# A graph kernel on one core: another order inside TensorE's tick, and gathers released by it

## The chip, the cores and the metric

The kernel runs on one core of a Trainium2 chip. Its engines are TensorE (PE in the profile; its weight loads are the row PEld), VectorE (DVE), ScalarE (ACT), GpSimd (POOL) and SyncE (SP), and 16 DMA engines move data. Each engine works through its own instructions in order; semaphores tie them together. The metric is the device time of one execution in microseconds (us).

## The reference

Two graph layers over 6250 nodes of 128 features and 100000 edges (`src`, `dst`, sorted by `dst`), each followed by a layer norm of the sum with its input.

```python
# first layer
radial = exp(coeff * (edge_weight - offsets)**2)            # 50 per edge
h = silu(concat([x[src], x[dst], radial]) @ Wm1 + bm1)
h = silu(h @ Wm2 + bm2)
out = segment_sum(h @ Wm3 + bm3, dst)
u = silu(concat([x, out]) @ Wu1 + bu1) @ Wu2 + bu2
x = layernorm(x + silu(u @ Wi1 + bi1) @ Wi2 + bi2)
# second layer
xt = logmap0(x); xs = xt[src]
a = sigmoid(concat([xs, xt[dst], edge_attr_128]) @ att_w.T + att_b)
s = xt + segment_sum(xs * a, src) + mean(edge_attr_128, src) + mean(edge_attr_128, dst)
x = layernorm(x + proj(expmap0(s)))
```

## The kernel before

The edges are cut into 196 chunks of 512 (`M`), each of four pieces of 128 edges. The stretch that the change touches is the first half: the first layer's edges and nodes, with the second layer's preparations. In it every engine has a loop of its own (`layer_sp`, `layer_pool`, `layer_act`, `layer_dve`, `layer_pe`) over the same numbered ticks (`TICKS`). In tick t each engine does each step for the chunk `chunk(t, lag)`, that is t - lag, so that the steps of one chunk lie some ticks apart.

The path of a chunk i:

- POOL gathers the source rows of its four pieces, one indirect DMA each (L1075), into one of six buffers (`NGP`). `buffer_free` makes it wait until chunk i - 6 has left the buffer: by the first product's count `h1p` for piece 0, and for pieces 1 to 3 by a further count each, one of messages (`w`), ranks (`rk`) and second product (`h2p`).
- VectorE makes one-hot tables in tick i (L1199 to L1209), takes counts and ranks up in tick i + 2 (L1190 to L1225), and in the same tick makes the mask of L1258 (semaphore `otd`). The mask is the last step of a plain tick of VectorE; L1184, the sum by `dst` of chunk t - 8, is its first. VectorE's tick t begins with a wait for the messages and ranks of TensorE's tick t - 1 (`small_done`) and with the loading of a register (`window`).
- TensorE counts and ranks in tick i + 1 (L1309 to L1314), transposes the gathered rows (L1335) and adds the first product (L1339, which needs the mask) in tick i + 3, does the second product in tick i + 5 (L1322, L1326) and the sum of messages by `dst` in tick i + 7 (L1299, called messages here).
- ScalarE applies silu to the first product (L1108) and to the second (L1088). SyncE loads what the first product needs, held back by `h1p` and `otd`.

Node blocks follow in 25 pairs. A pair passes through five ticks: TensorE begins it (L1371 to L1375), VectorE adds (L1283), ScalarE applies silu, TensorE transposes (L1363), VectorE copies (L1275), TensorE multiplies (L1356), ScalarE applies silu, TensorE multiplies again (L1347, L1349) and VectorE adds and takes statistics (L1264 to L1270). These stages stand last in the ticks of TensorE and VectorE. VectorE waits for L1363 and L1349 in the same tick in which TensorE does them.

From tick 190 (`R0`) the rows of the second layer's scatter are made beside the last chunks: VectorE (L984 to L1002), TensorE's row sums (`rows_pe`, L1016), read by VectorE (L976), ScalarE's sums (L946, L950, semaphore `lb`). After its last gather POOL scatters these rows, four indirect DMAs a chunk (L939), each chunk after its `lb`.

The order in a tick of TensorE before is: messages, counts and ranks, row sums, second product, transposes and first product, pair stages, stages of a batch of nodes.

Of the kernel before, what the change touches and what calls it, by code (L numbers as in the profile page):

```python
# [3 lines left out]
P = 128  # L4
# [13 lines left out]
NE, NGP, NOD = 8, 6, 4  # L18
NRD, NVAL, NQW = 6, 3, 4
# [17 lines left out]
def first_piece(m):  # L37

    return DUP // P if m == M - 1 else 0
# [155 lines left out]
def gnn_kernel(nc, A, out):  # L195
# [6 lines left out]
    V, S, T, G, SP = nc.vector, nc.scalar, nc.tensor, nc.gpsimd, nc.sync  # L202
# [3 lines left out]
    with ctx:  # L206

        def sb(name, shape, dt=f32):
            return ctx.enter_context(nc.sbuf_tensor(name, shape, dt))
# [13 lines left out]
        s = {n: ctx.enter_context(nc.semaphore(n)) for n in PRO + LAYER + NODES + ROWS + REST}  # L223
        g = dict(zip(GENERAL, [s[n] for n in REST] + [s[n] for n in PRO if n in USED and n not in ("ld", "b3", "lim")]))
        banks = [ctx.enter_context(nc.psum_tensor(f"bank{i}", [P, 512], f32)) for i in range(8)]
# [10 lines left out]
        ident, iota = cst[:, 0:128], cst[:, 128:256]  # L236
# [3 lines left out]
        onesb = sb("onesb", [P, P], bf16)  # L240
# [10 lines left out]
        wm2 = sb("wm2", [P, H])  # L251
# [8 lines left out]
        bm2r = sb("bm2r", [P, 4, H], bf16)  # L260
# [438 lines left out]
        gp = [take(ra, [4, H]) for _ in range(NGP)]  # L699
        rad = [take(ra, [ME]) for _ in range(4)]  # L700
        ohd = [take(ring, [4, W]) for _ in range(NOD)]
        qw = [take(ring, [H]) for _ in range(NQW)]
# [6 lines left out]
        h1 = [take(ring, [ME]) for _ in range(2)]  # L709
# [24 lines left out]
        def chunk(t, lag):  # L734

            return t - lag if 0 <= t - lag < M else None
# [317 lines left out]
        def buffer_free(e, i, n):  # L1054

            j = i - NGP
            if j >= 0:
                e.wait_ge(s["h1p"], j + 1)
                if n > 0 and j >= 3:
                    name, v = (("w", j - 2), ("rk", j + 4), ("h2p", j))[n - 1]  # L1060
                    e.wait_ge(s[name], v)

        def layer_pool(e):
# [225 lines left out]
        def layer_pe(e):  # L1289
            settled(e)  # L1290
            for t in TICKS:
                first = True
                i = chunk(t, 7)
                if i is not None:
                    small_free(e, t)
# [2 lines left out]
                    for n in range(4):  # L1298
                        k = T.matmul(small_bank(t)[:, 0:W], val[i % NVAL][:, n, :], ohd[i % NOD][:, n, :], start=(n == 0),  # L1299
                                     stop=(n == 3), skip_group_check=True)  # L1300
                    k.then_inc(s["w"], 1)
                    first = False
                i = chunk(t, 1)
                if i is not None:
# [3 lines left out]
                    for n in range(4):  # L1308
                        T.matmul(small_bank(t)[:, 344:344 + NB], l[:, n, :], h[:, n, 0:NB], start=(first and n == 0), stop=(n == 3),  # L1309
                                 skip_group_check=True)  # L1310
                    e.wait_ge(s["rks"], 12 + NG + i + 1)
                    T.matmul(small_bank(t)[:, 128:128 + NB], ltb[:, :], hsum[i % 3][:, 0:NB], start=False, stop=True,
                             skip_group_check=True)
                    T.matmul(small_bank(t)[:, 192:192 + NB], onesb[:, :], hsum[i % 3][:, 0:NB], start=False, stop=True,  # L1314
                             skip_group_check=True).then_inc(s["rk"], 1)
                    first = False
                rows_pe(e, t - R0, first)
                i = chunk(t, 5)
                if i is not None:
                    bk = banks[(2, 6)[i % 2]]  # L1320
                    e.wait_ge(s["h2"], i - 1)
                    T.matmul(bk[:, :], onesb[:, :], bm2r[:, :, :].rearrange("p s f -> p (s f)"), start=True, stop=False,  # L1322
                             skip_group_check=True)
                    e.wait_ge(s["h1"], i + 1)
                    for n in range(4):
                        k = T.matmul(bk[:, n * P:(n + 1) * P], h1[i % 2][:, n * P:(n + 1) * P], wm2[:, :], start=False, stop=True,  # L1326
                                     skip_group_check=True)
                    k.then_inc(s["h2p"], 1)
                i = chunk(t, 3)
                if i is not None:  # L1330
                    v, bk = gp[i % NGP], banks[(1, 5)[i % 2]]
                    e.wait_ge(s["h1"], i - 1)
                    e.wait_ge(s[f"gp{i % NGP}"], 64 * (i // NGP + 1) - 16 * first_piece(i))
                    for n in range(4):
                        T.matmul(bk[:, n * P:(n + 1) * P], v[:, n, :], ident, start=(n == 0), stop=False, is_transpose=True,  # L1335
                                 skip_group_check=True)
                    e.wait_ge(s["otd"], i + 1)
                    e.wait_ge(s[f"qw{i % NQW}"], 16 * (i // NQW + 2))
                    T.matmul(bk[:, :], qw[i % NQW], rad[i % NRD], start=False, stop=True, skip_group_check=True).then_inc(  # L1339
                        s["h1p"], 1)  # L1340
                j, bl, n = pair_at(t, 4)
                if j is not None:
                    bk = banks[4]
                    tables_read(e, t)
                    e.wait_ge(s["nr"], j + 1)
                    for u in range(n):
                        T.matmul(bk[:, u * P:(u + 1) * P], onesb[:, :], bias3[:, 2, :], start=(u == 0), stop=False,  # L1347
                                 skip_group_check=True)
                        k = T.matmul(bk[:, u * P:(u + 1) * P], nr[:, u, :], wi2[:, :], start=False, stop=True,  # L1349
                                     skip_group_check=True)  # L1350
                    k.then_inc(s["n3"], 1)
                j, bl, n = pair_at(t, 3)
                if j is not None:
# [3 lines left out]
                             skip_group_check=True).then_inc(s["n2"], 1)  # L1357
                j, bl, n = pair_at(t, 2)
                if j is not None:
                    tables_read(e, t)  # L1360
                    e.wait_ge(s["nu"], j + 1)
                    for u in range(n):
                        k = T.transpose(banks[4][:, u * P:(u + 1) * P], nu[:, u, :], ident)  # L1363
                    k.then_inc(s["n1"], 1)
                j, bl, n = pair_at(t, 0)
                if j is not None:
# [3 lines left out]
                    for u, b in enumerate(bl):  # L1370
                        T.matmul(banks[4][:, u * P:(u + 1) * P], xT[:, b * P:(b + 1) * P], wu1[:, 0, :], start=(u == 0), stop=False,  # L1371
                                 skip_group_check=True)
                        T.matmul(banks[4][:, u * P:(u + 1) * P], onesb[:, :], bias3[:, 1, :], start=False, stop=False,
                                 skip_group_check=True)
                        k = T.matmul(banks[4][:, u * P:(u + 1) * P], acch[:, b * P:(b + 1) * P], w31[:, :], start=False, stop=True,  # L1375
                                     skip_group_check=True)
# [753 lines left out]
```

## Time and profile before

| what | value |
|---|---|
| time, median of 3 runs | 2109.6 us (2108.58 to 2110.56) |
| the profiled execution's own time | 2106.25 us |
| its span in the profile | 2104.3 us |
| TensorE busy | 1548.1 us |
| VectorE busy | 1694.4 us |
| ScalarE busy | 1359.2 us |
| POOL busy | 1497.8 us |
| indirect gathers of POOL, first to last start | 782, 32.5 to 1014.4 us |
| indirect scatters of POOL, first to last start | 782, 1015.6 to 2006.6 us |

The profile is of one execution, whose time stands beside its span. Busy shares are means over stages with different limits. The granted clock is the share of TensorE's full speed that it was given in a stretch: 1 is 2.4 GHz, 0.5 is 1.2 GHz. In a timeline a row gives start, duration, engine, line, operation, tiles and how many instructions were put together; in brackets, where there is one, the idle time before it and what ended it. "issue" is idle time in which the engine waited for nothing that the profile shows.

### The profile page before, as it was taken

What the parts mean: (1) busy time and instruction counts of PE and PEld (TensorE: products, weight loads), DVE (VectorE), ACT (ScalarE), POOL (GpSimd) and SP (SyncE); (2) the same over time, 40 slices, a digit from 0 to 9 for tenths busy, and PEclk for the clock granted to TensorE, in tenths of its full rate; (3) what the DMA queues carried; (4) which work ended last, traced back from release to release, by engine and by line L of the source; (5) the groups of instructions that cost most, each with busy time, mean ns of one, the idle gap of its engine ahead of it and who ended that gap; (6) DMA issues with size and microseconds to landing.
All of it is one profiled execution on the core that took longest, in us unless ns stands there. A gap on an engine that the chain in (4) does not pass through costs nothing.

```text
span 2104.3 us, 41844 instructions
## 1 busy us (share of the span) xinstructions
PE 1548.1 (74%) x11127; PEld 1333.9 (63%) x11225; DVE 1694.4 (81%) x5532; ACT 1359.2 (65%) x3965; POOL 1497.8 (71%) x1568
## 2 busy tenths in 40 slices
PE   7787888888888878887874434677778777777850
PEld 7566666666676666666774333666668777777850
DVE  6877888788888888888766543799998788888897
ACT  4887787778787877987654533588884443444344
POOL 2777777777777777777777777777777777777710
PEclk9899999999999999998865555699999989999985
DMA  8676767776654444434464444788887878888832
GB/s 243 152 181 152 176 169 172 155 177 159 156 126 105 106 106 102 103 93 126 117 172 111 117 114 126 191 231 228 236 210 224 222 223 228 230 225 250 257 107 62
DMA packets 345732, 349.33 MB, mean 166 GB/s; under 512 B 67728, under 2 KB 273546, under 8 KB 345489
## 3 DMA queue, kind: packets, MB, share of 16 engines
q1 hardware_dynamic: 292193, 241.07, 45.5%
q0 software_dynamic: 50048, 103.80, 16.9%
q10 hardware_dynamic: 3248, 1.71, 0.3%
q8 instruction: 94, 1.54, 0.3%
q14 instruction: 149, 1.22, 0.2%
HBM read 249.30 MB, written 94.33 MB: 163 GB/s over the span
## 4 chain that ended last, share of the span: by engine, by line
DVE 38%; POOL 26%; issue 14%; DVEq 8%; PE 7%; DMA 4%; ACT 3%; SPq 1%; POOLq 0%; ACTq 0%
POOL gtab L939 18%; POOL ra L1075 8%; DVEq L763 7%; DVE ring L1199 4%; DVE ring L1209 3%; DVE rt L993 3%; DVE ring L1214 3%; DVE bank L1223 2%; PE bank L1661 2%; DVE ring L1204 2%; DVE ring L1220 2%; DVE ring L1201 2%; DVE ra L1184 2%; DVE ring L1549 1%; DVE ring L984 1%
## 5 line engine op out<-in xcount | busy, mean ns | idle before, releaser
L1075 POOL DMA_INDIRECT ra<-ptab,gis x782 | 744.8, 952 | 270.1 <-issue 226.1
L939 POOL DMA_INDIRECT gtab<-ring,idx x782 | 752.8, 963 | 239.4 <-issue 233.6
L955 ACT ACTIVATE rt<-rt 128x254 f32<-128x254 f32 x536 | 215.3, 403 | 294.6 <-DVE rt L995 294.6
L1016 PE MATMUL bank<-ring 128*128 128x78 f32 x1568 | 260.0, 323 | 124.2 <-DMA ring<-in_edge_attr 83.2
L1016 PEld LDWEIGHTS bank<-ring 128*128 128x128 f32 x1568 | 246.4, 239 | 134.6 <-issue 106.5
L1299 PEld LDWEIGHTS bank<-ring 128*128 128x128 f32 x1568 | 197.5, 195 | 147.7 <-DVE ra L1184 129.1
L1299 PE MATMUL bank<-ring 128*128 128x78 f32 x1568 | 209.7, 278 | 65.3 <-DVE ring L1191 60.6
L1661 PE MATMUL bank<-ring 128*128 128x130 f32 x1374 | 193.2, 291 | 55.6 <-DVE ra L1574 39.9
L1646 PE MATMUL bank<-rt 128*128 128x126 f32 x1072 | 168.6, 308 | 83.1 <-DVE rt L995 67.3
L1326 PE MATMUL bank<-wm,ring 128*128 128x128 f32 x1568 | 216.6, 284 | 10.5 <-ACT ring L1108 4.9
L1326 PEld LDWEIGHTS bank<-wm,ring 128*128 128x128 f32 x1568 | 213.9, 199 | 11.4 <-ACT ring L1108 5.7
L1661 PEld LDWEIGHTS bank<-ring 128*128 128x128 f32 x1374 | 172.8, 199 | 65.4 <-DVE ra L1574 45.8
L1646 PEld LDWEIGHTS bank<-rt 128*128 128x128 f32 x1072 | 152.3, 219 | 93.2 <-issue 93.1
L1088 ACT ACTIVATE ring<-bank 128x512 f32<-128x512 f32 x196 | 116.2, 593 | 137.5 <-PE bank L1326 135.3
L950 ACT ACTIVATE ring<-ring 128x206 f32<-128x206 f32 x248 | 89.7, 363 | 131.3 <-DVE ring L1002 131.1
L1335 PE MATMUL bank<-cst,ra 128*128 128x128 f32 x784 | 126.8, 287 | 46.3 <-DMA ra<-ptab,gis 46.2
L1339 PE MATMUL bank<-ra,ring 128*128 128x512 f32 x264 | 148.7, 646 | 4.1 <-DVE ra L1258 3.3
L1184 DVE TENSOR_TENSOR ra<-ra,bank 128x78 f32 x196 | 46.4, 237 | 130.8 <-issue 125.0
L993 DVE SCALAR_TENSOR_TENSOR rt<-cst,rt,bank 128x125 f32<-128x125 f32 x536 | 147.8, 340 | 0.0
L1108 ACT ACTIVATE ring<-bank,bcol 128x512 f32<-128x512 f32 x196 | 134.7, 687 | 14.7 <-PE bank L1339 11.0
L1540 DVE TENSOR_SCALAR rt<-rt,cst 128x512 f32<-128x512 bf16 x134 | 67.3, 503 | 88.3 <-DMA rt<-bval 87.1
L1199 DVE TENSOR_TENSOR ring<-bank,lo_d 128x512 bf16<-128x512 f32 x196 | 134.0, 683 | 0.0
(274 smaller groups left out, 3591.7 us busy)
## 6 DMA issues: line engine op xcount, KB each, us to landing
ring<-in_edge_attr SPq DMA_DIRECT2D x196, 256.0 KB, 3.9
ring<-gtab SPq DMA_DIRECT2D x89, 393.0 KB
gtab<-ring SPq DMA_DIRECT2D x41, 687.8 KB
ra<-in_edge_weight SPq DMA_DIRECT2D x132, 128.0 KB
ring<-gtab SPq DMA_DIRECT2D x49, 327.5 KB
ring<-reld SPq DMA_DIRECT2D x196, 78.0 KB
ring<-gtab SPq DMA_DIRECT2D x49, 262.0 KB
ra<-ptab,gis POOLq DMA_INDIRECT x782
```

Source lines behind the costliest of these rows:

```text
L763: return eng.value_load(baser[0:1, m:m + 1], min_val=0, max_val=TOP)
L939: G.indirect_dma_start(out=gtab[group_of(i)][:, :], out_offset=bass.IndirectOffsetOnAxis(ap=idx[:, n, i:i + 1], axis=0), in_=row[i % NE][: ...
L955: k = S.activation(prl[i % NPR][:, n, :], prl[i % NPR][:, n, :], ACT.Identity, accum_out=lgs[i % 2][:, n:n + 1])
L993: V.scalar_tensor_tensor(out=v[:, n, H:H + NM], in0=iota[:, 0:NM], scalar=srcm[:, n, i:i + 1], in1=bk[:, n, 0:NM], op0=ALU.is_equal, op1=A ...
L1016: k = T.matmul(bk[:, 256:256 + W], row[i % NE][:, n, 0:H], od2[i % NO2][:, n, :], start=(first and n == 0), stop=(n == 3), skip_group_chec ...
L1075: G.indirect_dma_start(out=gp[i % NGP][:, n, :], out_offset=None, in_=ptab[:, :], in_offset=bass.IndirectOffsetOnAxis(ap=gis[:, n, i:i + 1 ...
L1199: V.tensor_tensor(l, iotap.rearrange("p (o b) -> p o b", o=1).to_broadcast([P, 4, P]), lo["d"][:, :, i:i + 1].to_broadcast([P, 4, P]), ALU ...
L1299: k = T.matmul(small_bank(t)[:, 0:W], val[i % NVAL][:, n, :], ohd[i % NOD][:, n, :], start=(n == 0), stop=(n == 3), skip_group_check=True)
L1326: k = T.matmul(bk[:, n * P:(n + 1) * P], h1[i % 2][:, n * P:(n + 1) * P], wm2[:, :], start=False, stop=True, skip_group_check=True)
L1339: T.matmul(bk[:, :], qw[i % NQW], rad[i % NRD], start=False, stop=True, skip_group_check=True).then_inc(s["h1p"], 1)
L1646: k = T.matmul(banks[(1, 2)[i % 2]][:, n * P:n * P + NM + 1], lkf[i % 2][:, n * P:(n + 1) * P], tw[i % NLK][:, 0:NM + 1], start=(n == 0), ...
L1661: k = T.matmul(bk[:, j * (H + 2):(j + 1) * (H + 2)], coh1[(u - 4) % NCO][:, j * nk + n, :], ct[(u - 4) % NCT][:, j * nk + n, 0:H + 2], sta ...
```

## The change

TensorE's tick now begins with transposes and first product, then come second product, messages, counts and ranks, row sums; pair stages and batch stages stay last. In `buffer_free` the counts for pieces 1 to 3 follow that order: second product, messages, ranks, each with the number that belongs to the tick of the first product for which piece 0 waits. Every instruction stays; two blocks move, unaltered in themselves.

```diff
@@ buffer_free
                 e.wait_ge(s["h1p"], j + 1)
                 if n > 0 and j >= 3:
-                    name, v = (("w", j - 2), ("rk", j + 4), ("h2p", j))[n - 1]
+                    name, v = (("h2p", j - 1), ("w", j - 3), ("rk", j + 3))[n - 1]
                     e.wait_ge(s[name], v)
@@ layer_pe
             for t in TICKS:
                 first = True
+                i = chunk(t, 3)
+                if i is not None:
+                    v, bk = gp[i % NGP], banks[(1, 5)[i % 2]]
+                    e.wait_ge(s["h1"], i - 1)
+                    e.wait_ge(s[f"gp{i % NGP}"], 64 * (i // NGP + 1) - 16 * first_piece(i))
+                    for n in range(4):
+                        T.matmul(bk[:, n * P:(n + 1) * P], v[:, n, :], ident, start=(n == 0), stop=False, is_transpose=True,
+                                 skip_group_check=True)
+                    e.wait_ge(s["otd"], i + 1)
+                    e.wait_ge(s[f"qw{i % NQW}"], 16 * (i // NQW + 2))
+                    T.matmul(bk[:, :], qw[i % NQW], rad[i % NRD], start=False, stop=True, skip_group_check=True).then_inc(
+                        s["h1p"], 1)
+                i = chunk(t, 5)
+                if i is not None:
...
+                    k.then_inc(s["h2p"], 1)
                 i = chunk(t, 7)
                 if i is not None:
                     small_free(e, t)
...
                 rows_pe(e, t - R0, first)
-                i = chunk(t, 5)
...
-                i = chunk(t, 3)
...
                 j, bl, n = pair_at(t, 4)
```

## Rows read from the trace of the kernel before

**Rows 1.** The page's first part: busy us, share of the span, instructions.

```profile
PE 1548.1 (74%) x11127; PEld 1333.9 (63%) x11225; DVE 1694.4 (81%) x5532; ACT 1359.2 (65%) x3965; POOL 1497.8 (71%) x1568
```

**Rows 2.** Waits of POOL, whole span: us in total, times, longest.

```profile
POOL gtab L939 <- issue: 233.6, 763, 1.2
POOL ra L1075 <- issue: 226.1, 742, 0.3
```

**Rows 3.** Instructions of lines L1075 and L939: ns minimum/median/maximum, first and last start.

```profile
L1075 POOL DMA_INDIRECT ra<-ptab,gis x782: 940/944/1222, 32.5 to 1014.4; - x196
...
L939 POOL DMA_INDIRECT gtab<-ring,idx x782: 952/958/1222, 1015.6 to 2006.6; - x196
```

**Rows 4.** Window of L1075: us, POOL busy (instructions), granted clock, DMA share, GB/s.

```profile
0.00:199.50 199.50, 126.87 (x132) 0.92 0.74 182
```

**Rows 5.** Windows of L1339: us, PE busy (matmuls), PEld busy (loads), clock, DMA share, GB/s.

```profile
0.00:199.50 199.50, 34.05 (x58) 9.39 (x58) 0.92 0.74 182
0.00:600.00 600.00, 126.42 (x221) 34.84 (x222) 0.96 0.71 171
```

**Rows 6.** Timeline around the pair stage of tick 168.

```profile
868.31 0.66 PE L1335 MATMUL bank<-cst,ra 128*128 128x128 f32 x4 [0.70 <-DMA ra<-ptab,gis]
868.80 1.02 PE L1339 MATMUL bank<-ra,ring 128*128 128x512 f32 x2
...
870.05 0.44 PE L1349 MATMUL bank<-wi,ring 128*128 128x128 f32 x2
...
870.53 0.42 DVE L1264 TENSOR_TENSOR rx<-rx,bank 128x256 f32<-128x256 f32 x1 [0.29 <-PE bank L1349]
...
871.55 1.05 PE L1326 MATMUL bank<-wm,ring 128*128 128x128 f32 x8
```

**Rows 7.** Timeline of the last chunks and the first scattered rows.

```profile
1031.49 0.54 DVE L1258 TENSOR_SCALAR ra<-ring,cst 78x512 f32<-78x512 bf16 x1
...
1032.98 2.00 PE L1016 MATMUL bank<-ring 128*128 128x78 f32 x8 [2.39 <-DVE ring L984]
...
1037.56 0.48 DVE L1258 TENSOR_SCALAR ra<-ring,cst 78x512 f32<-78x512 bf16 x1
...
1040.04 0.42 DVE L1275 COPY ring<-bank 128x256 f32<-128x256 f32 x1 [2.00 <-PE bank L1363]
...
1046.21 0.48 DVE L1258 TENSOR_SCALAR ra<-ring,cst 78x512 f32<-78x512 bf16 x1
...
1051.36 0.42 DVE L1264 TENSOR_TENSOR rx<-rx,bank 128x256 f32<-128x256 f32 x1 [1.18 <-PE bank L1349]
...
1055.81 0.19 ACT L950 ACTIVATION_READ_ACCUMULATOR ring<-ring 128x1 f32 x1
...
1057.06 0.95 POOL L939 DMA_INDIRECT gtab<-ring,idx  x1 [1.22 <-issue]
```

**Rows 8.** Timeline of two early ticks without a pair.

```profile
207.71 1.09 PE L1299 MATMUL bank<-ring 128*128 128x78 f32 x8 [1.28 <-DVE ring L1191]
...
210.33 0.48 DVE L1258 TENSOR_SCALAR ra<-ring,cst 78x512 f32<-78x512 bf16 x1
...
210.87 1.12 PE L1339 MATMUL bank<-ra,ring 128*128 128x512 f32 x2
...
211.18 0.24 DVE L1184 TENSOR_TENSOR ra<-ra,bank 128x78 f32 x1 [0.36 <-issue]
...
214.60 0.48 DVE L1258 TENSOR_SCALAR ra<-ring,cst 78x512 f32<-78x512 bf16 x1
...
216.61 0.24 DVE L1184 TENSOR_TENSOR ra<-ra,bank 128x78 f32 x1 [1.53 <-issue]
```

**Rows 9.** Windows: us, busy us of PE, PEld, DVE, ACT, POOL, granted clock, DMA share, GB/s.

```profile
678.00:880.00 202.00, 164.59 (x1319) 136.18 (x1339) 170.70 (x608) 164.00 (x239) 152.82 (x162) 1.00 0.41 104
1020.00:1040.00 20.00, 17.51 (x104) 15.02 (x105) 14.41 (x49) 13.47 (x39) 15.12 (x17) 0.76 0.41 117
```

**Rows 10.** The page's costliest groups: busy us, mean ns, idle before.

```profile
L1075 POOL DMA_INDIRECT ra<-ptab,gis x782 | 744.8, 952 | 270.1 <-issue 226.1
```

More of the change, by code:

```diff
@@ L1292, in layer_pe @@
                 first = True
+                i = chunk(t, 3)
[12 more added lines that the diff above has]
+                if i is not None:
+                    bk = banks[(2, 6)[i % 2]]
+                    e.wait_ge(s["h2"], i - 1)
+                    T.matmul(bk[:, :], onesb[:, :], bm2r[:, :, :].rearrange("p s f -> p (s f)"), start=True, stop=False,
+                             skip_group_check=True)
+                    e.wait_ge(s["h1"], i + 1)
+                    for n in range(4):
+                        k = T.matmul(bk[:, n * P:(n + 1) * P], h1[i % 2][:, n * P:(n + 1) * P], wm2[:, :], start=False, stop=True,
+                                     skip_group_check=True)
+                    k.then_inc(s["h2p"], 1)
                 i = chunk(t, 7)
@@ L1317, in layer_pe @@
                 rows_pe(e, t - R0, first)
-                i = chunk(t, 5)
[L1319 to L1328, printed above, removed]
-                i = chunk(t, 3)
[L1330 to L1340, printed above, removed]
                 j, bl, n = pair_at(t, 4)
```

## The prediction

> **What bounds the kernel now.** I read the busy shares first, then the waits of the engine that turned out to matter, then single ticks. The shares mislead: VectorE is busiest with 81%, GpSimd (POOL) has 71% [rows 1]. But POOL's own waits name nobody. Before 742 of its 782 gathers and before 763 of its 782 scatter calls the idle time is "issue", 226.1 and 233.6 us, which is 0.30 us each [rows 2]. Gathers start from 32.5 to 1014.4 us and last 0.944 us in the middle case, scatters from 1015.6 to 2006.6 us at 0.958 us [rows 3]. That is (1014.4 - 32.5)/781 = 1.257 us a gather, 5.03 us a chunk of four, and (2006.6 - 1015.6)/781 = 1.269 us a scatter. So POOL walks through its 1564 calls with one seam between the halves, and the span ends some 98 us after its last call. Whatever shortens the time must shorten POOL's calls; whatever lengthens it must make POOL wait.
>
> Where could POOL wait? At a gather, for buffers: POOL is held by what TensorE has freed. At 199.5 us 132 gathers have begun, chunks 0 to 32 [rows 4], and 58 matmuls of the first product, two a chunk, are done: 29 chunks [rows 5]. Chunk 33 needs the buffer of chunk 27, the 28th, so the consumers hold one tick, some 5 us, in hand. By 600 us 221 matmuls make 110.5 chunks: 81.5 in 400.5 us, 4.91 us a tick against POOL's 5.03. The consumers catch up. Later it is they who wait for gathers (0.70 us at 868.31 [rows 6]). At a scatter, for rows: ScalarE's last step of row 8 ends at 1056.00, and the scatter at 1057.06 has 1.22 us of idle in front of it instead of 0.30 [rows 7]. This is the one place where POOL is late, by 0.92 us. A later row 8 is paid one for one; an earlier one gives back 0.92 at most.
>
> **The change: work.** Every matmul, semaphore and DMA is there before and after; only the order in TensorE's tick and the names in POOL's waits differ. In a tick set by VectorE, the mask ends at 210.81, and the first product, which needs it, at 211.99: 1.18 us later [rows 8]. Transposes before it need only the gather. After the change the second product, messages and ranks follow. Their length back to back is read at tick 168: from the end of the pair's stage, 870.49, to the end of the second product, 872.60, lie messages, ranks and second product, 2.11 us [rows 6]. So TensorE ends its tick 1.18 + 2.11 = 3.29 us after the mask. VectorE's next mask comes 214.60 - 210.33 = 4.27 us after this one, and its next-but-one tick needs those results only behind that mask: 0.98 us to spare, on top of the 0.37 or 1.53 us that pass before its first add either way (211.18 and 216.61 against masks ending at 210.81 and 215.08 [rows 8]). Behind the transposes' wait for a gather now stand second product, messages and ranks, and behind these VectorE's next tick; where gathers set the pace (0.70 us before the transposes [rows 6]) VectorE starts some 2 us later in each 5.03 us, and has the 0.7 us and the rest of 5.03 - 4.27 to finish its mask before the gather after next. Cost: nothing, covered by VectorE's 4.27 us; without that cover, whatever exceeds it per tick, to which the lockstep rival gives a price.
>
> **The change: releases.** Before, piece 0 waits for the first product and pieces 1 to 3 for messages, ranks and second product of the tick behind it. After, they wait for second product, messages and ranks of the same tick. In both orders all three come within the 2.11 us of work behind the product, the new first after about 1.1 us, the last after 2.1, while POOL comes to pieces 1 to 3 after 1.26, 2.5 and 3.8 us. They never wait longer than piece 0 did, and piece 0's condition is not touched. Gain: nothing, since 742 gathers wait for nothing that has a name [rows 2]; POOL has no other queue behind it. SyncE's loads wait for first product and mask, whose distance stays 1.18 us; so do the DMAs that it issues. ScalarE gets the second product some 2.3 us after the mask instead of around it, two ticks before messages need its result: covered by a tick of 4.27 us or more.
>
> **The change: pair stages.** They stay last in TensorE's tick, and here the order costs. At tick 168 the gather lands for transposes at 868.31, the product ends at 869.82, the stage of L1349 at 870.49, and VectorE's L1264 starts at 870.53 after 0.29 us of wait [rows 6]. With second product, messages and ranks put between, L1349 ends 2.11 us later: VectorE loses 2.1 us there (bounds 1.8, if 0.29 was partly its own, and 2.4 with another such wait on top). The same happens at earlier pairs, but there the next gather sets the pace again; after tick 168 VectorE sets it, so this loss stays.
>
> Two waits in the overlap answer to the change as well. At tick 196 the mask ends at 1038.05, and L1275 waits 2.00 us for L1363, which stood behind a row block begun at 1032.98 at half speed (2.00 us for the shape that took 1.09 in a quiet tick [rows 7, 8]). In the new order TensorE starts with tick 195's mask, 1032.03: plus 3.29, 1.1 of rows and 0.67 for the stage (870.49 - 869.82 [rows 6]) makes 1037.1, before VectorE asks: -2.0 us. At tick 198 L1349 ends at mask 1046.69 + 3.29 + 1.1 + 0.67 = 1051.75 instead of about 1051.32: +0.4.
>
> Last, the clock. In 678 to 880 us the granted clock is 1.00; in 1020 to 1040 it is 0.76 [rows 9], so some ticks from 185 on run at 1.2 GHz. There 1.18 + 2.11 + 1.1 of rows, 4.4 us, become about 8.1, by 2.00 to 1.09, while masks are 1037.56 - 1031.49 = 6.1 us apart. A slow tick of which VectorE must now await the end costs 0 to 8.1 + 0.37 - 6.1 = 2.4 us; the old order gave rows and ranks first and hid that. I take the middle, 1.2 us, once.
>
> Sum for row 8: 2.1 - 2.0 + 0.4 + 1.2 = +1.7 us. POOL is already late there, so it goes through: 2106.25 + 1.7 = 2107.95 for an execution like the profiled one. That one lies 3.35 under the median of 2109.6, so I forecast a median of **2111.3 us**, +0.08%: inside the 0.2% (4.2 us) that I take as what a measurement of this kernel can tell.
>
> **Rivals.** *Delay made up*: VectorE's gaps before its adds absorb the 2.1 us by row 8. Sum -0.9 to +1: 2108.7 to 2110.6. For it: small gaps in every tick; against: they look like its own.
>
> *Half clock at the hand-over*: TensorE runs at 1.2 GHz in tick 196 or 198. At 196 the wait becomes 1032.03 + 8.1 + 0.67 - 1038.05 = 2.75, so +0.7 instead of -2.0; at 198, 8.1 - 4.4 = 3.7 comes on top. Sums 4.4, 5.4 or, both, 8.1: 2114.0 to 2117.7, middle 2115.0. For it: the row at 1032.98.
>
> *The other side, lockstep in the fill*: TensorE's whole tick now hangs on the mask, and VectorE's next on ranks at its end. If each hand-off costs so much that 0.98 us don't cover it, say a tick grows by 0.25 to 5.16 us, 81.5 ticks lose 0.13 against POOL, 10.6 us, less the 5 in hand: +5.6, 2115.2. It decides where the tick passes 5.03 us; against it stand the 0.98 us.
>
> *Clock lost in the gather waits*: in 678 to 880 us TensorE begins each tick with a wait. At half clock the 1.51 + 2.11 us from the gather to the tick's end [rows 6] become 6.6 against 5.03; over 40 ticks that is 64 us: 2174. The granted clock of 1.00 there, with the same waits before the transposes, speaks against it. The Trainium skill, "TensorE: Matmul & The Clock Gate", section "HAM oscillation — how this bites in real kernels", describes such a loop, which halts for a DMA each turn and restarts slowly each turn; by it the 64 us would come, and the clock of [rows 9] does not agree.
>
> *VectorE is the bound*: then the 2.1 us of tick 168 count at each of the 25 pairs, 52 us: 2162. The 0.30 before POOL's calls speaks against. The Trainium skill, "Perfetto Trace Analysis", section "Identifying the Most-Contended Engine", takes the engine with the highest occupancy for the bottleneck; by that it would be VectorE, and the waits of [rows 2] say otherwise.
>
> *Faster*: the profiled gathers' mean of 0.952 us is 0.008 over the middle one [rows 3, 10]; if calmer releases took all of that, 782 x 0.008 = 6.3 us: about 2103.3. Nothing here ties long gathers to the order.
>
> **Numbers.** Small loss as summed, 2110.6 to 2113.8: 0.50. Delay made up: 0.17. Half clock: 0.20. Lockstep 0.04, clock lost 0.02, VectorE 0.02, faster 0.05. Faster by over 0.2% is the last, 0.05; within 0.2% the first two, 0.67; slower the other four, 0.28. The range goes from 2107.0, below the second case, to 2117.7, the end of the third.
>
> **What would show it.** Right: "issue" of 0.30 before POOL's gathers throughout; first product 1.18 us after the mask where VectorE sets the pace; L1264's wait for L1349 about 2.1 us longer at tick 168; L1275's 2.00 gone at tick 196; the idle before row 8's scatter about 2.9 us; last scatter at 2008. Wrong: named waits before gathers (lockstep), a granted clock near 0.5 at 678 to 880, or a last scatter that moved by less than 1 or more than 4 us.

## The result and the profile after

The changed kernel takes 2116.27 us in the median of 5 runs (2114.55 to 2119.73), the kernel before 2109.35 us in 5 runs beside it: a ratio of 1.0033, 95% interval 1.0022 to 1.0044, that is 6.9 us more. This lies in the range given (2107.0 to 2117.7), 5 us above the time given, and on the side of "slower by over 0.2%" that had got 0.28. The profiled execution of the changed kernel took 2116.27 us, its median; that of before took 2106.25 us, 3.1 us under its median. So a comparison of the two traces has 10.0 us to explain, and some 3 of them belong to the lucky trace of before; the first experiment comes back to this.

First the waits of POOL in the changed kernel, over the whole span (us, times, longest), against [rows 2]:

```profile
POOL gtab L939 <- issue: 234.8, 760, 3.3
POOL ra L1075 <- issue: 222.5, 730, 0.3
...
POOL ra L1075 <- PE bank L1313: 9.0, 23, 0.9
POOL ra L1075 <- PE bank L1303: 5.1, 11, 2.0
```

In the changed file L1299 are the transposes, L1303 is the first product, L1313 the second, L1322 the messages, L1337 the ranks. Before, no wait in front of a gather was longer than a plain dispatch of 0.3 us. Now gathers wait up to 2.0 us for the first product and up to 0.9 for the second. Six waits of 0.34 us or more, one at 63 us and five between 291 and 486 us, come to 3.8 us beyond the usual 0.3. Before the rows POOL waits 4.6 us beyond it instead of 0.9. With 1.9 us of longer gather calls and 0.8 behind the last scatter that makes the 10.0, rounded.

Why POOL has to wait is seen in the count of first products, two matmuls a chunk, as in [rows 5]:

```profile
0.00:199.50 199.50, 35.27 (x56) 9.45 (x56) 0.91 0.72 179
0.00:600.00 600.00, 132.13 (x216) 34.48 (x216) 0.93 0.69 168
```

80 chunks between 199.5 and 600 us, 5.01 us a tick, where before there were 81.5, 4.91 us. The consumers hardly catch up with POOL's 5.03 us any more; they move beside it, and a disturbance reaches it. The granted clock over 600 us is 0.93 instead of 0.96. For 190 to 300 us the windows (busy us of PE, PEld, DVE, ACT, POOL, then the clock) say, of the kernel before and of the changed one:

```profile
190.00:300.00 110.00, 94.52 (x681) 71.15 (x693) 88.82 (x304) 85.17 (x114) 83.16 (x89) 0.99 0.70 170
```

```profile
190.00:300.00 110.00, 86.83 (x598) 66.67 (x598) 82.83 (x282) 77.81 (x103) 83.04 (x88) 0.88 0.69 168
```

The changed kernel has ticks in which TensorE is slow and VectorE has to wait for it. One of them:

```profile
235.46 0.48 DVE L1258 TENSOR_SCALAR ring<-ring,cst 78x512 f32<-78x512 bf16 x1
...
236.00 2.08 PE L1303 MATMUL bank<-ring 128*128 128x512 f32 x2 [1.71 <-DVE ring L1258]
...
239.72 0.48 DVE L1258 TENSOR_SCALAR ra<-ring,cst 78x512 f32<-78x512 bf16 x1
...
240.71 0.18 PE L1337 MATMUL bank<-ring,onesb 128*128 128x49 bf16 x1
...
242.53 0.23 DVE L1184 TENSOR_TENSOR ra<-ra,bank 128x78 f32 x1 [2.32 <-issue]
```

The mask ends at 235.94, the first product takes 2.08 us instead of 1.12 [rows 8], and the ranks end at 240.89, 4.95 us after the mask instead of the 3.29 of the prediction. VectorE's next mask ends at 240.20, so VectorE waits 0.69 us for the ranks before it can load its register and add. Between 190 and 700 us it waits for ranks in 15 ticks, 10.5 us in all; in the kernel before, the ranks were there each time.

POOL's longest wait began otherwise. The timeline of the changed kernel around it:

```profile
406.12 0.23 DVE L1184 TENSOR_TENSOR ra<-ra,bank 128x78 f32 x1 [4.08 <-issue]
...
409.53 0.48 DVE L1258 TENSOR_SCALAR ra<-ring,cst 78x512 f32<-78x512 bf16 x1
410.06 2.08 PE L1303 MATMUL bank<-ra,ring 128*128 128x512 f32 x2 [5.53 <-DVE ra L1258]
...
412.36 1.61 PE L1313 MATMUL bank<-wm,ring 128*128 128x128 f32 x8
412.41 0.94 POOL L1075 DMA_INDIRECT ra<-ptab,gis  x1 [2.03 <-PE bank L1303]
...
414.15 0.55 DVE L1258 TENSOR_SCALAR ring<-ring,cst 78x512 f32<-78x512 bf16 x1
414.24 0.95 POOL L1075 DMA_INDIRECT ra<-ptab,gis  x1 [0.89 <-PE bank L1313]
414.79 0.18 PE L1337 MATMUL bank<-ring,onesb 128*128 128x49 bf16 x1
...
416.63 0.24 DVE L1184 TENSOR_TENSOR ra<-ra,bank 128x78 f32 x1 [1.93 <-issue]
```

VectorE sits idle for 4.08 us ahead of L1184 at 406.12, although the ranks that it needs have been there since 399.8. The pause is its own, where it loads its register; the kernel before has it in front of the same sum, and kernels without the load do not (experiment 5):

```profile
394.94 0.24 DVE L1184 TENSOR_TENSOR ra<-ra,bank 128x78 f32 x1 [3.77 <-issue]
```

There the consumers were far enough ahead, and no gather waited. Here the mask comes late by the pause and ends at 410.01. TensorE has stood idle for 5.53 us; its first product takes 2.08 us, the level of 1.2 GHz (granted clock 0.50 from 409.5 to 412.5), and the second 1.61 instead of 1.05. The ranks end at 414.97, 4.96 us after the mask. VectorE is through with its own tick at 414.70 and starts the next at 416.63: 0.27 us of that is for the ranks, the rest its register. The two waits of POOL that follow, 2.03 and 0.89 us, are 2.3 of the 3.8 us. So the new order did not make this pause; it took away the lead that had covered it.

A first product of over 1.46 us is found 14 times between 190 and 700 us, against 4 times before (the messages, which stood first in the tick before, take over 1.4 us once there and twice here).

At the end of the gathers and in the overlap with the scatters (timeline, against [rows 7]):

```profile
1047.38 0.41 DVE L1275 COPY ring<-bank 128x256 f32<-128x256 f32 x1
...
1055.82 1.92 PE L1313 MATMUL bank<-wm,ring 128*128 128x128 f32 x8
1057.53 1.54 PE L1322 MATMUL bank<-ring 128*128 128x78 f32 x8
...
1060.66 0.42 DVE L1264 TENSOR_TENSOR rx<-rx,bank 128x256 f32<-128x256 f32 x1 [2.81 <-PE bank L1349]
...
1066.35 0.96 POOL L939 DMA_INDIRECT gtab<-ring,idx  x1 [3.26 <-issue]
```

L1275's wait of 2.00 us is gone. At tick 198 the second product and the messages run slowly (1.92 and 1.54 us instead of 1.05 and 1.01, granted clock 0.66 from 1055 to 1060), L1349 comes late, and L1264 waits 2.81 us instead of 1.18. POOL stands idle for 3.26 us before row 8, which starts at 1066.35 instead of 1057.06: the 9.3 us that the last scatter shows as well:

```profile
L939 POOL DMA_INDIRECT gtab<-ring,idx x782: 954/959/1186, 1021.3 to 2015.9; - x196
```

How the 9.3 us come together is read from the ends of the mask (L1258) in both traces, tick by tick:

| tick | before | changed | later by |
|---|---|---|---|
| 12 | 105.01 | 108.46 | 3.5 |
| 32 | 205.25 | 209.60 | 4.4 |
| 72 | 403.47 | 414.70 | 11.2 |
| 122 | 643.00 | 661.63 | 18.6 |
| 165 | 855.08 | 862.94 | 7.9 |
| 184 | 961.31 | 969.51 | 8.2 |
| 185 | 969.90 | 979.50 | 9.6 |
| 197 | 1046.69 | 1054.29 | 7.6 |
| row 8 ready (L950) | 1055.99 | 1065.29 | 9.3 |

The consumers lose 18.6 us in the fill. The first 3.5 are there by tick 12: at its first sum, 86.57, VectorE waits 3.7 us for the ranks, and every trace with the new order from the start has such a wait (3.0 to 4.7 us), none with the old. Most of the 18.6 is eaten by their head start on POOL; when the gathers set the pace again, 5.4 us are left (the last gather for tick 168, of chunk 165, ends at 872.06 instead of 866.63: 3.8 us of waits and 1.6 of slightly longer calls and gaps). On top of these 5.4 VectorE is 2.4 late at tick 165, loses 0.35 by tick 184 and 1.4 at tick 185, gets 2.0 back by tick 197 and loses 1.7 at tick 198. 5.4 + 2.4 + 0.35 + 1.4 - 2.0 + 1.7 = 9.3, rounded.

### The profile page after: what moved, and what is told of

The parts are those of the page before. It is cut to its first block, busy times and chain, and to the rows that moved or that the text cites. A ratio compares the mean times of both kernels' runs of the same rounds, so it can differ in the third digit from the quotient of the medians.

```text
span 2114.4 us, 42126 instructions
## 1 busy us (share of the span) xinstructions
PE 1535.3 (73%) x11225; PEld 1320.7 (62%) x11225; DVE 1692.6 (80%) x5532; ACT 1358.2 (64%) x3965; POOL 1499.9 (71%) x1568
## 3 DMA queue, kind: packets, MB, share of 16 engines
q8 instruction: 94, 1.54, 0.3%
## 4 chain that ended last, share of the span: by engine, by line
DVE 40%; POOL 23%; issue 13%; PE 8%; DVEq 8%; DMA 3%; ACT 3%; SPq 1%; POOLq 0%; ACTq 0%
POOL gtab L939 23%; DVEq L763 7%; DVE ring L1199 4%; DVE ring L1209 4%; DVE ring L1214 3%; DVE bank L1223 3%; PE bank L1303 2%; DVE ring L1220 2%; DVE rt L993 2%; DVE ring L1204 2%; DVE ring L1201 2%; PE bank L1313 2%; DVE ra L1184 2%; DMA ring<-btab 1%; DVE ring L1549 1%
## 5 line engine op out<-in xcount | busy, mean ns | idle before, releaser
L1075 POOL DMA_INDIRECT ra<-ptab,gis x782 | 746.7, 955 | 273.8 <-issue 222.5
L939 POOL DMA_INDIRECT gtab<-ring,idx x782 | 753.0, 963 | 242.9 <-issue 234.8
L1016 PE MATMUL bank<-ring 128*128 128x78 f32 x1568 | 257.2, 320 | 113.9 <-DMA ring<-in_edge_attr 86.0
L1313 PEld LDWEIGHTS bank<-wm,ring 128*128 128x128 f32 x1568 | 224.7, 207 | 79.9 <-issue 73.0
L1303 PE MATMUL bank<-ra,ring 128*128 128x512 f32 x264 | 159.0, 687 | 112.4 <-DVE ra L1258 111.1
L1313 PE MATMUL bank<-wm,ring 128*128 128x128 f32 x1568 | 223.3, 289 | 0.0
L1646 PE MATMUL bank<-rt 128*128 128x126 f32 x1072 | 163.3, 301 | 81.1 <-DVE rt L995 66.2
L1322 PE MATMUL bank<-ring 128*128 128x78 f32 x1568 | 203.4, 274 | 4.9 <-DVE ra L1184 4.9
L1646 PEld LDWEIGHTS bank<-rt 128*128 128x128 f32 x1072 | 146.7, 212 | 91.5 <-issue 91.3
L1322 PEld LDWEIGHTS bank<-ring 128*128 128x128 f32 x1568 | 196.1, 196 | 5.2 <-DVE ra L1184 5.2
L950 ACT ACTIVATE ring<-ring 128x206 f32<-128x206 f32 x248 | 89.7, 363 | 135.8 <-DVE ring L1002 135.7
L1184 DVE TENSOR_TENSOR ra<-ra,bank 128x78 f32 x196 | 46.3, 236 | 149.6 <-issue 140.7
L1299 PE MATMUL bank<-cst,ra 128*128 128x128 f32 x784 | 124.0, 281 | 15.6 <-ACT ring L1108 8.1
```

Source lines behind the costliest of these rows:

```text
L939: G.indirect_dma_start(out=gtab[group_of(i)][:, :], out_offset=bass.IndirectOffsetOnAxis(ap=idx[:, n, i:i + 1], axis=0), in_=row[i % NE][: ...
L1016: k = T.matmul(bk[:, 256:256 + W], row[i % NE][:, n, 0:H], od2[i % NO2][:, n, :], start=(first and n == 0), stop=(n == 3), skip_group_chec ...
L1075: G.indirect_dma_start(out=gp[i % NGP][:, n, :], out_offset=None, in_=ptab[:, :], in_offset=bass.IndirectOffsetOnAxis(ap=gis[:, n, i:i + 1 ...
L1646: k = T.matmul(banks[(1, 2)[i % 2]][:, n * P:n * P + NM + 1], lkf[i % 2][:, n * P:(n + 1) * P], tw[i % NLK][:, 0:NM + 1], start=(n == 0), ...
```

## Experiments

Each ratio is to the kernel before on the same chip.

**1. The counts alone, in both orders.** The new order with the old counts:

```diff
-                    name, v = (("h2p", j - 1), ("w", j - 3), ("rk", j + 3))[n - 1]
+                    name, v = (("w", j - 2), ("rk", j + 4), ("h2p", j))[n - 1]
```

> The new order in TensorE's tick, but pieces 1 to 3 of a gather wait for the old counts (messages, ranks, second product, one tick further on). Theory A, the order: TensorE's work lies in one burst behind the mask, the idle stretch ahead of it is longer, first and second product then run at half clock in some ticks of the fill, VectorE waits for the ranks at the burst's end, and the consumers fall back until POOL waits; the counts play no part. It expects the time of the changed kernel, 2114 to 2119 us, and named waits before gathers of 3 to 6 us in all. Rival B, the counts: the new counts themselves hold gathers back. It expects the time of the kernel before, 2108 to 2111 us, and no named waits over 0.34 us before gathers.

Measured: 2121.48 us against 2107.97, a ratio of 1.0058 (1.0045 to 1.0071). Slower than expected, and in POOL's waits the messages (L1322) are now the longest:

```profile
POOL ra L1075 <- PE bank L1322: 21.7, 18, 4.6
...
POOL ra L1075 <- PE bank L1337: 7.6, 12, 4.3
```

With the old counts piece 1 waits for messages that in the new order stand behind the *next* first product, a tick away (timeline of this kernel):

```profile
414.46 2.08 PE L1303 MATMUL bank<-ra,ring 128*128 128x512 f32 x2 [5.54 <-DVE ra L1258]
...
418.46 1.83 PE L1322 MATMUL bank<-ring 128*128 128x78 f32 x8
...
420.57 0.95 POOL L1075 DMA_INDIRECT ra<-ptab,gis  x1 [4.56 <-PE bank L1322]
```

So the counts are not what loses; with the old ones the new order stands at 1.0058 instead of 1.0033. The other way round, the old order with the new counts:

> The old order in TensorE's tick, with the new counts for pieces 1 to 3 of a gather. In the old order these counts are all reached before the first product that piece 0 waits for, so they hold nothing: the time of the kernel before within 2 us, no named wait over 0.34 us before a gather after chunk 6. If the counts carry part of the loss by themselves, it is 2 us or more slower, with named waits at gathers.

Measured: 2110.24 against 2111.03 us, 0.9997 (0.9988 to 1.0006). In the old order the counts do nothing that can be told from noise. Its profiled execution (2108.68 us) shows something about the trace of before: here row 8 is ready at 1058.56, 2.6 us later than in the trace of before, and POOL waits before rows 6 to 8, with every instruction in the old order. So some 2 to 3 us of the 10.0 between the two traces are a matter of the single execution.

**2. TensorE kept busy ahead of the mask.** In the changed kernel:

```diff
-                    for n in range(4):
-                        T.matmul(bk[:, n * P:(n + 1) * P], v[:, n, :], ident, start=(n == 0), stop=False, is_transpose=True,
-                                 skip_group_check=True)
+                    for k in range(3):
+                        for n in range(4):
+                            T.matmul(bk[:, n * P:(n + 1) * P], v[:, n, :], ident, start=(n == 0), stop=False, is_transpose=True,
+                                     skip_group_check=True)
```

> The new order, with the four transposes done three times over before the first product waits for the mask (same result; 1.2 us more work of TensorE in a tick, in a stretch where it would stand idle). Theory A, by the clock: the idle stretch before the first product gets shorter, it runs at full clock, the tick ends 3.3 us after the mask; fewer than 5 ticks between 190 and 700 us with a first product over 1.5 us (15 in the changed kernel), the consumers lose under 6 us by chunk 110 instead of 16, no gather waits; time 2109 to 2113 us. Rival C, lockstep without the clock: VectorE waits for ranks at the burst's end whatever the clock; more work in the tick makes it no better: 2115 to 2120 us, with the waits before gathers still there.

Measured: 2112.90 against 2107.97 us, 1.0025 (1.0016 to 1.0034). In the trace theory A holds: two first products over 1.46 us between 190 and 700 us, the clock of 190 to 300 us back at 0.97, the first product of chunk 110 ends 8.0 us later than before instead of 16.0, and after chunk 6 no wait at a gather is over 0.4 us until the last chunk.

```profile
190.00:300.00 110.00, 98.38 (x795) 82.46 (x794) 85.22 (x291) 81.99 (x109) 83.42 (x88) 0.97 0.71 170
```

VectorE waits for ranks in 2 ticks between 190 and 700 us, 2.2 us in all, instead of 15 and 10.5. So more work in the tick makes the consumers faster, which rival C had ruled out. But 8.0 us is more than the 6 that theory A allowed, the time is at the upper end of its range, and the interval overlaps that of the changed kernel: that the time fell is not shown. Rows 5 to 8 still find POOL waiting (2.27 us at row 5).

**3. Pair stages right behind the first product.** The whole group of pair stages moves from the end of TensorE's tick to behind the first product:

```diff
                         s["h1p"], 1)
+                j, bl, n = pair_at(t, 4)
...
+                    k.then_inc(s["n0"], 1)
                 i = chunk(t, 5)
...
                 rows_pe(e, t - R0, first)
-                j, bl, n = pair_at(t, 4)
...
-                    k.then_inc(s["n0"], 1)
                 batch_pe(e, t)
```

> The new order, with the pair stages put right behind the first product instead of last. Theory A: the pair stages account only for what is lost from tick 168 on (2.6 us there, 2.8 us of wait at tick 198), the waits before gathers in the fill stay: 2 to 4 us less than the changed kernel, 2112 to 2114 us; POOL's waits at the first scattered rows shrink from 5.5 us to under 3. Rival D, the pair stages are the whole of it: 2108 to 2110 us, and the waits before gathers are gone too.

Measured: 2147.19 us, 1.0183 (1.0159 to 1.0207): a miss for both. The stages wait for ScalarE, and now second product, messages and ranks wait behind them (timeline; L1327 is the transposing stage, L1119 ScalarE's silu, L1374 the ranks in this file):

```profile
888.35 0.69 PE L1327 MATMUL bank<-cst,ring 128*128 128x128 f32 x2 [4.03 <-ACT ring L1119]
...
889.26 1.91 PE L1350 MATMUL bank<-wm,ring 128*128 128x128 f32 x8
...
891.44 0.94 POOL L1075 DMA_INDIRECT ra<-ptab,gis  x1 [3.59 <-PE bank L1350]
...
893.84 0.24 DVE L1184 TENSOR_TENSOR ra<-ra,bank 128x78 f32 x1 [4.34 <-PE bank L1374]
```

In this order they are worse off behind the first product than last in the tick.

**4. One block moved alone.** Only first product to the head:

```diff
-                i = chunk(t, 5)
...
-                    k.then_inc(s["h2p"], 1)
                 i = chunk(t, 7)
...
                 rows_pe(e, t - R0, first)
+                i = chunk(t, 5)
...
+                    k.then_inc(s["h2p"], 1)
                 j, bl, n = pair_at(t, 4)
```

> Only the first product (with its transposes) moves to the head of TensorE's tick; second product stays behind messages, ranks and row sums, before the pair stages; new counts for the gathers. Theory A: the idle stretch before the first product is as long as in the changed kernel, so as many ticks at half clock, but the ranks come 1.1 us earlier, so a slow tick costs VectorE about 0.5 us where it cost 1.2; the consumers lose 5 to 9 us by chunk 110, POOL waits under 1 us at gathers, and the pair stages still lose: 2111 to 2115 us. Rival C (lockstep by the order alone, cost by where the ranks stand): 2109 to 2111 us. If moving the second product had no part in the loss: 2115 to 2118 us.

Measured: 2117.10 us against 2107.97, 1.0044 (1.0031 to 1.0056): by the time, the case in which moving the second product had no part. The fill behaves better than any of the cases had it (VectorE waits for ranks in no tick, 4 slow first products between 190 and 700 us, as before; the first product of chunk 110 ends 5.9 us late; no wait at gathers from 100 to 980 us), yet the time is no better. In the trace it is lost at the end: waits at gathers of chunks 189 and 195, and 4.51 us before row 5 in this execution. So the fill cannot be all.

From the kernel before, only the second product moved, behind the first product at the tick's end, with the old counts:

```diff
                 rows_pe(e, t - R0, first)
-                i = chunk(t, 5)
...
-                    k.then_inc(s["h2p"], 1)
                 i = chunk(t, 3)
...
+                i = chunk(t, 5)
...
+                    k.then_inc(s["h2p"], 1)
                 j, bl, n = pair_at(t, 4)
```

> The old order and the old counts, with one block moved: the second product goes from before the transposes to behind the first product, ahead of the pair stages. Messages and ranks stay at the head of the tick, so nothing that VectorE's next tick waits for stands behind the mask; only the pair stages do, 1.1 us further on. Theory A': the loss comes from what stands behind the first product: here only a hand-over loss of about 1.1 us and no waits at gathers from chunk 10 on; 2108 to 2111.5 us. If an idle stretch before the mask is enough to lose (less work ahead of it, so slow ticks and waits at gathers as in the changed kernel): 2113 to 2117 us, more than 10 first products over 1.5 us between 190 and 700 us.

Measured: 2116.86 against 2111.03 us, 1.0030 (1.0020 to 1.0040). The profiled execution took 2111.97 us, the fastest of nine and 4.9 under their median, so its trace shows only part of the loss. The fill is that of before, but at chunk 195 POOL waits 5.6 us for the second product:

```profile
POOL ra L1075 <- PE bank L1338: 12.7, 21, 5.6
```

This edit makes piece 3's old count late by a tick, as in the first experiment, so it does not separate what I wanted to separate. The first of its two expectations fails; the second has the time right, but not its sign (8 slow first products, not over 10, and no waits in the fill).

**5. A shorter tick of VectorE.** In the changed kernel and in the kernel before the sum by `dst` goes into one fixed window, so both leave the first layer's sums out of the result:

```diff
-                    v = acch[:, bass.ds(window(V, i), W)]
+                    v = acch[:, (NB - 1) * H:(NB - 1) * H + W]
```

> The changed kernel, but VectorE's sum by dst (L1184) adds into one fixed window instead of a window whose place it loads into a register first; so the first layer's sums are left out of the result, and every second tick of VectorE loses a stretch of about 1.2 us. Theory A: that stretch, on even ticks, is what makes TensorE's idle time before the first product long enough to be slow after it; without it the slow first products between 190 and 700 us fall from 14 to under 4, the consumers stay ahead of the gathers, no named waits after chunk 10; at most 5 us over the same edit in the old order. Rival C (the order alone): the waits at gathers stay, 3 us or more.

> The kernel before with the same fixed window (the first layer's sums are left out of the result): the partner of the run before it. POOL sets the pace, so all theories expect the time of the kernel before or up to 1.5 us less, 2106 to 2110 us, with no named waits at gathers.

Measured: new order 2112.24 against 2111.03 us, 1.0003 (0.9994 to 1.0012); old order 2109.07 us, 0.9992 (0.9983 to 1.0001). The two differ by 0.11%, 2.5 us in the mean of their runs, where the orders differed by 0.33%, and no gather waits after chunk 6 in either. But the step that I had put between is wrong: slow first products do not vanish, there are 14 of them with the new order and 16 with the old. With VectorE faster the consumers are 9 and 13 us ahead of those in the kernel before at chunk 20, wait for gathers through most of the fill, and slow ticks there make no gather wait. So slow ticks alone do not make POOL wait; they do where the consumers have no lead. The edit does not say which part of VectorE's tick takes the lead away: besides the 1.2 us of every second tick it removes the pauses at chunks 21 and 63, of 6.4 to 6.7 and 3.4 to 4.2 us in every one of the twelve traces here with the register's load.

**6. The two halves of the loss.** The order switched at tick 150, new counts throughout; the second of the two has `new = t >= SWITCH`, and the last run the first one's edit with the transposes of experiment 2 in ticks before 150:

```diff
+        SWITCH = 150
...
                 first = True
+                new = t < SWITCH
                 i = chunk(t, 3)
-                if i is not None:
+                if new and i is not None:
...
                 i = chunk(t, 5)
-                if i is not None:
+                if new and i is not None:
...
                 rows_pe(e, t - R0, first)
+                i = chunk(t, 5)
+                if not new and i is not None:
...
+                i = chunk(t, 3)
+                if not new and i is not None:
...
                 j, bl, n = pair_at(t, 4)
```

> The changed kernel again, as partner of the three runs beside it: 5 to 9 us over the kernel before; waits before gathers in the fill of 3 to 6 us in all.

> The new order in ticks before 150 and the old order from tick 150 on; new counts for the gathers. Theory E, two losses that add up: the fill costs POOL its waits before gathers (3.8 us in the changed kernel's profile), the end of the gathers' stretch and the overlap with the scattered rows cost the rest. Here only the first is left: waits before gathers of 3 to 6 us before 600 us, row 8 finds POOL at work or waits under 1.5 us, 3 to 6 us over the kernel before. If the fill's loss were made up later, it is within 2 us of the kernel before; if everything is lost in the fill, it is as slow as the changed kernel and the run from tick 150 costs nothing.

> The old order in ticks before 150 and the new order from tick 150 on; new counts. Theory E: no waits before gathers in the fill; VectorE goes 2.5 us later behind the gathers from tick 162 on, gets 2 back at tick 196 and loses 0.4 to 1.7 at tick 198; POOL waits 3 to 5 us before rows 5 to 8 in all; 2 to 4 us over the kernel before. If the end plays no part: within 1 us of the kernel before.

> As the run with the new order before tick 150 and the old one from there, with the transposes done three times over in the ticks before 150. Theory A and E together: the repeated transposes keep TensorE at full clock, so the waits before gathers between 100 and 700 us go (one of 1 to 2 us at chunk 6 stays), and the end is that of the kernel before: within 2.5 us of it. If the clock is not what the fill loses by: as much over the kernel before as the run without the repetition, 3 to 6 us.

| kernel | us | before | ratio (95%) |
|---|---|---|---|
| changed kernel again | 2116.72 | 2108.69 | 1.0033 (1.0023 to 1.0044) |
| new order before tick 150 | 2112.42 | 2108.69 | 1.0021 (1.0011 to 1.0030) |
| new order from tick 150 | 2111.62 | 2108.69 | 1.0008 (0.9999 to 1.0017) |
| new before 150, transposes three times | 2112.38 | 2108.69 | 1.0018 (1.0009 to 1.0027) |

By the times theory E holds within the intervals: 0.21% and 0.08% make 0.29% of 0.33%, although the interval of the second reaches just below nothing. By the traces it holds less well. The kernel with the new order before tick 150 has only 1.6 us of waits at gathers beyond the usual 0.3, not 3 to 6, and row 8 waits 1.56 us. The changed kernel's second trace has 4.1 us of them, 9 slow first products and a clock of 0.92 from 190 to 300 us, where the first had 14 and 0.88. The trace of the kernel with the new order from tick 150 has no wait over 0.4 us at a gather after chunk 6, VectorE's mask of tick 165 ends 6.9 us later than in the trace of before (861.98 against 855.08; 1.8 of it the gathers' own), and POOL waits before rows 5 to 8:

```profile
POOL gtab L939 <- issue: 236.9, 767, 3.3
...
POOL gtab L939 <- ACT ring L950: 7.5, 11, 2.5
```

What the end costs is seen in POOL's waits before the rows, beyond the usual 0.3 us. In the four traces with the old order at the end and an unaltered VectorE they come to 0.9 (the kernel before), 3.4 (new counts alone), 2.6 and 4.2 us (second and fourth row of the table); in the four with the new order and the new counts there to 4.6 and 5.5 (the changed kernel twice), 7.2 (from tick 150) and 5.5 us (experiment 2). The new order loses more there each time, some 3 us in the mean, and the trace of before is the luckiest of its kind.

The last kernel is a miss. Its trace has no wait at a gather over 0.34 us after chunk 6, its clock between 190 and 300 us is 0.97, VectorE waits 2.2 us for ranks between 190 and 700 us (6.6 without the repetition), and yet its time is that of its partner. POOL waits 4.2 us before its rows 6 to 8, but there the order is the old one, which shows up to 3.4 by itself. The wait of VectorE's first sum for ranks stays (3.0 us). So it is shown that the repeated transposes remove slow ticks and named waits in the fill; that the clock carries the 0.21% is not.

## Why the prediction came out as it did

**The time is in the range, and that is luck.** By its own signs the prediction was wrong: waits with a name stand before gathers, and the last scatter moved by 9.3 us, where over 4 was to refute it. The upper part of the range, 2114.0 to 2117.7 us, was there for half clock at the hand-over, and of that the traces show 1.7 us at tick 198, where the case had 4.1; the time came there mostly by the fill, for which the sum had nothing.

**POOL as the bound, counts neutral: right.** Gathers and scatters last as long as before in the middle case (0.945 and 0.959 us), and what the change costs is mostly POOL's waiting at gathers and at rows 6 to 8 (7.5 of the 10.0 us between the traces), the two places named. The counts by themselves show neither gain nor loss (0.9997).

**"Cost: nothing, covered by VectorE's 4.27 us": this step failed.** The sum of 3.29 us is right at full clock: the ranks of the changed kernel end that long after the mask in plain ticks. But I let TensorE run at half clock only from tick 185 on. The windows of [rows 5] had 0.92 and 0.96 for the fill; I read them for their counts and not for their clock. The new order leaves TensorE without work between the end of a tick and the mask, and in slow ticks the ranks come 4.96 us after it, which 4.27 does not cover: 0.69 us of wait for VectorE, 10.5 us in 15 ticks between 190 and 700 us. That is the path of the lockstep rival, to which I gave 0.04, but not its price: the mean tick is 5.01 us, not 5.16, and stays under POOL's 5.03. POOL waits where a slow tick or a pause of VectorE's own meets consumers without a lead, 3.8 us in the profile against the rival's 5.6, and 2.3 of them follow the pause of 4.08 us, which the prediction does not have. The Trainium skill, "TensorE: Matmul & The Clock Gate", section "HAM oscillation — how this bites in real kernels", has a loop that halts each turn and restarts slowly; I weighed it against the stretch from 678 to 880 us, where the clock is 0.98 after the change too, and not against the fill, where the halts are for the mask and the clock of 190 to 300 us fell to 0.88.

**The hand-over's terms: right in kind, sized low.** Tick 168's +2.1 was 2.4 by tick 165 and 2.7 by tick 170 (8.1 less the gathers' 5.4), but not as the named wait that I wanted to see: L1264 starts at 878.68, right behind VectorE's own mask, because VectorE already runs late behind the ranks. Tick 196's -2.0 was -2.0. The slow tick's 1.2 was 1.4, at tick 185. Tick 198's +0.4 was +1.7, by the half clock of the second rival. Together 3.9 instead of 1.7 (9.3 less 5.4); timed alone, the part from tick 150 costs 0.08%, with an interval that reaches from nothing to 0.17%.

**"Clock lost in the gather waits", "VectorE is the bound", "faster": did not come.** 2174 and 2162 us were far off.

**Open.** How much of the 0.21% lost before tick 150 is the clock's. The traces have a chain for it (idle, half clock, late ranks, late VectorE, POOL's waits), and a shorter tick of VectorE takes most of the loss away, its pauses with it; but with the slow ticks and the waits at gathers removed by repeated transposes the time stayed. Nor did first product alone at the head of the tick, without late ranks in the fill, come out faster. So that the order costs 0.33% is shown, twice; through what in the fill is not. Single executions differ by 2 to 3 us before the first rows alone, which is as much as what is left to explain. No version tried is faster than the kernel before.

## What to carry to other kernels

When blocks are moved on an engine that is not the bound, add up not only what the next engine waits for but also where the moved engine now stands idle, and price the block behind that idle time at the lower clock if windows of that very stretch show less than 1.00. A spare of 0.98 us a tick does not cover a slow tick that lasts 1.7 us longer. Before a wait is put down to the change, look for the same pause in the trace of before: a lead of some microseconds may have been hiding it. Where buffers are released by counts, order and counts must move together: with the old counts the new order is at 1.0058 instead of 1.0033. And before two traces are subtracted, see how far each one lies from the median of its runs.

## What the runs showed of the hardware

A first product of the same shape takes 1.12 us at 210.87 in the kernel before, with no idle time ahead of it and at a granted clock of 1.00, and 2.08 us at 410.06 in the changed one, after 5.53 us of idle and at 0.50. Doing twelve transposes instead of four in every tick made the consumers faster: the first product of chunk 110 came 8.0 us earlier than without them, the granted clock from 190 to 300 us was 0.97 instead of 0.88; in the kernel switched at tick 150 it came 4.0 us earlier, with the same two clocks. In every kernel here that loads a register ahead of L1184, VectorE pauses for 3.4 to 4.2 us before the sum of chunk 63 and for 6.4 to 6.7 us before that of chunk 21; the two kernels without the load have neither pause. What the load waits for there is not shown.
